# Inverse roots moved from GpSimd's power to ScalarE's square root and VectorE's reciprocal in three stages of a graph-and-expert layer

## The diff under test

Where GpSimd computed (variance + eps) to the power -0.5, ScalarE now takes the square root with eps as its bias, and VectorE the reciprocal. In the weight stage this puts two square roots at the end of ScalarE's program, and two reciprocals and two products into VectorE's. In the gather stage a square root goes between two of ScalarE's copies of a row tile and a reciprocal into `normal` on VectorE. In the light stage GpSimd keeps only the bias; the shift, two operations before, is one VectorE instruction; the square root's result and the x buffers become two and four; the loads run seven tiles ahead in place of five; and the steps stand in another order on ScalarE and VectorE.

```diff
@@ -20,8 +20,8 @@
...
 
-    def __init__(self, sem, n=1):
-        self.sem, self.n, self.credit = sem, n, 2 * n
+    def __init__(self, sem, n=1, ahead=2):
+        self.sem, self.n, self.credit = sem, n, ahead * n
 
@@ -146,8 +146,8 @@
...
 
-    def flow(name, n=1):
-        return Flow(sem(name), n)
+    def flow(name, n=1, ahead=2):
+        return Flow(sem(name), n, ahead)
 
@@ -318,6 +318,7 @@
...
         stats = S.sb("stats", [P, TILES, 6])
+        dev = S.sb("dev", [P, 2, TILES])
         st_a = S.sb("st_a", [P, TILES])
@@ -359,7 +360,8 @@
...
         s_stat = sem("s_stat")
-        s_pow = sem("s_pow")
+        s_root = sem("s_root")
+        s_dev = sem("s_dev")
         f_slot = flow("f_slot_a", 2)
@@ -436,15 +438,6 @@
...
 
-                ops = ((st_b, st_a, eps_c, ALU.add), (rs_all, st_b, mhalf, ALU.pow),
-                       (st_b, st_a, rs_all, ALU.mult), (st_b, st_b, rs_all, ALU.mult),
-                       (st_b, st_b, eps_c, ALU.add), (r2_all, st_b, mhalf, ALU.pow))
-                e.wait_ge(s_stat, 7)
-                for k, (o, a, b, op) in enumerate(ops):
-                    b = b.broadcast_to([P, TILES]) if b is eps_c or b is mhalf else b[:, :]
-                    e.tensor_tensor(o[:, :], a[:, :], b, op).then_inc(s_pow, 1)
-                    e.wait_ge(s_pow, k + 1)
-
                 e.wait_ge(s_padout, 16 * PADS)
@@ -501,6 +494,11 @@
...
                                      scale=gcol[:, c:c + 1] if folded[n] else 1.0).then_inc(s_hi, 1)
+                e.wait_ge(s_cons, 13)
+                e.wait_ge(s_stat, STATISTICS_OPS)
+                e.activation(dev[:, 0, :], st_a[:, :], ACT.Sqrt, bias=eps_c).then_inc(s_dev, 1)
+                e.wait_ge(s_root, 3)
+                e.activation(dev[:, 1, :], st_b[:, :], ACT.Sqrt, bias=eps_c).then_inc(s_dev, 1)
 
@@ -609,6 +607,14 @@
...
 
+                e.wait_ge(s_stat, STATISTICS_OPS)
+                e.wait_ge(s_dev, 1)
+                e.reciprocal(rs_all[:, :], dev[:, 0, :]).then_inc(s_root, 1)
+                e.wait_ge(s_root, 1)
+                e.tensor_tensor(st_b[:, :], st_a[:, :], rs_all[:, :], ALU.mult).then_inc(s_root, 1)
+                e.wait_ge(s_root, 2)
+                e.tensor_tensor(st_b[:, :], st_b[:, :], rs_all[:, :], ALU.mult).then_inc(s_root, 1)
+
                 e.tensor_scalar(pad_col_i[0:TILES, :], ps_e[0:TILES, 128:129], float(P - 1), None, ALU.add)\
@@ -618,6 +624,8 @@
...
                 e.wait_ge(s_cons, 13)
+                e.wait_ge(s_dev, 2)
+                e.reciprocal(r2_all[:, :], dev[:, 1, :]).then_inc(s_root, 1)
                 for c in range(C):
@@ -1529,13 +1537,14 @@
...
         f_qs, f_tq, f_qh, f_ql, f_po = flow("f_qs5"), flow("f_tq5"), flow("f_qh5"), flow("f_ql5"), flow("f_po5")
-        f_xnb, f_y, f_st, f_mv, f_rs = flow("f_xnb5"), flow("f_y5"), flow("f_st5"), flow("f_mv5"), flow("f_rs5", 2)
+        f_xnb, f_y, f_st, f_mv, f_rs = flow("f_xnb5"), flow("f_y5"), flow("f_st5"), flow("f_mv5"), flow("f_rs5")
+        f_dev = flow("f_dev5")
         f_u, f_tu, f_uh, f_ul, f_ph = flow("f_u5"), flow("f_tu5"), flow("f_uh5"), flow("f_ul5"), flow("f_ph5")
...
         flows = [f_from, f_pace, *g_in, f_hot, f_emm, f_add, x_in, xn_in, qs_in, xm_out, f_qs, f_tq, f_qh, f_ql, f_po,
-                 f_xnb, f_y, f_st, f_mv, f_rs, f_u, f_tu, f_uh, f_ul, f_ph, f_hb, f_hg, f_th, f_hh, f_hl, f_pf, f_sum,
-                 f_xm]
+                 f_xnb, f_y, f_st, f_mv, f_dev, f_rs, f_u, f_tu, f_uh, f_ul, f_ph, f_hb, f_hg, f_th, f_hh, f_hl,
+                 f_pf, f_sum, f_xm]
 
@@ -1599,18 +1608,8 @@
...
 
-                def root(m):
-                    e.wait_ge(f_mv.sem, f_mv.after(m))
-                    e.wait_ge(f_u.sem, f_u.after(m - 1))
-                    e.wait_ge(f_rs.sem, f_rs.after(m - 1))
-                    e.tensor_tensor(sc[:, :], mv[:, 1:2], eps_c, ALU.add).then_inc(f_rs.sem, 1)
-                    e.wait_ge(f_rs.sem, f_rs.after(m, 1))
-                    e.tensor_tensor(rs[:, :], sc[:, :], mhalf, ALU.pow).then_inc(f_rs.sem, 1)
-
                 def tile(m):
                     for k in range(STEPS):
-                        if k == 3:
-                            root(m)
                         gather(m * STEPS + k, k % 2)
@@ -1683,6 +1682,9 @@
...
                     e.activation(AH[:, :, :], PMT[:, :, :], ACT.Copy).then_inc(f_qh.sem, 1)
+                    e.wait_ge(f_mv.sem, f_mv.after(m))
+                    e.wait_ge(f_rs.sem, f_rs.after(m - 1))
+                    e.activation(sc[:, :], mv[:, 1:2], ACT.Sqrt, bias=eps_c).then_inc(f_dev.sem, 1)
                     e.wait_ge(f_tu.sem, f_tu.after(m))
@@ -1767,7 +1769,13 @@
...
 
+                def root(m):
+                    e.wait_ge(f_dev.sem, f_dev.after(m))
+                    e.wait_ge(f_u.sem, f_u.after(m - 1))
+                    e.reciprocal(rs[:, :], sc[:, :]).then_inc(f_rs.sem, 1)
+
                 def normal(m):
+                    root(m)
                     e.wait_ge(f_rs.sem, f_rs.after(m))
@@ -1827,31 +1835,33 @@
...
         Es = Scope()
-        XM = Es.two("XMp", [P, D])
+        XMS = 4
+        XM = [Es.sb(f"XMp{s}", [P, D]) for s in range(XMS)]
         Z = Es.two("Ze", [P, D])
...
         rs1 = Es.two("rs1", [P, 1])
-        sc1 = Es.sb("sc1", [P, 1])
+        sc1 = Es.two("sc1", [P, 1])
         nb1 = Es.two("nb1", [P, 1])
-        nb0 = Es.sb("nb0", [P, 1])
         PTZ = [Es.ps(f"PTZ{s}", [P, C, P]) for s in range(2)]
         PLG = [Es.ps(f"PLG{s}", [P, D]) for s in range(2)]
-        xm_in, x1_out, z_out = transfers("xm_in"), transfers("x1_out"), transfers("z_out")
+        xm_in = transfers("xm_in", credit=0, period=XMS)
+        x1_out, z_out = transfers("x1_out"), transfers("z_out")
         f_xb = flow("f_xb")
-        f_x1 = flow("f_x1")
+        f_x1 = flow("f_x1", 1, XMS)
         f_st1 = flow("f_st1")
         f_mv1 = flow("f_mv1")
-        f_rs1 = flow("f_rs1", 4)
+        f_rs1 = flow("f_rs1", 2)
+        f_dev1 = flow("f_dev1")
         f_z = flow("f_z")
...
         f_la = flow("f_la")
-        flows = [xm_in, x1_out, z_out, f_xb, f_x1, f_st1, f_mv1, f_rs1, f_z, f_tz, f_zh, f_zl, f_lg, f_la]
+        flows = [xm_in, x1_out, z_out, f_xb, f_x1, f_st1, f_mv1, f_dev1, f_rs1, f_z, f_tz, f_zh, f_zl, f_lg, f_la]
 
@@ -1865,13 +1875,15 @@
...
                     e.wait_ge(f_x1.sem, f_x1.after(t))
-                    e.dma_start(tile_rows(zx_d, t)[:, D:2 * D], agg[:, bass.ds(t * D, D)]).then_inc(x1_out.sems[s], 16)
+                    e.dma_start(zx_d.rearrange("(t p) d -> t p d", p=P)[bass.ds(t, 1), :, D:2 * D]
+                                .rearrange("t p d -> p (t d)"), agg[:, bass.ds(t * D, D)])\
+                        .then_inc(x1_out.sems[s % 2], 16)
 
...
                     e.wait_ge(f_z.sem, f_z.after(t))
-                    e.dma_start(tile_rows(zx_d, t)[:, 0:D], Z[s][:, :]).then_inc(z_out.sems[s], 16)
-
-                stages(e, TILES, (5, load_xm), (3, store), (1, store_z))
+                    e.dma_start(tile_rows(zx_d, t)[:, 0:D], Z[s % 2][:, :]).then_inc(z_out.sems[s % 2], 16)
+
+                stages(e, TILES, (7, load_xm), (3, store), (1, store_z), period=XMS)
                 for s in range(2):
@@ -1882,19 +1894,7 @@
...
 
-                def root(t, s):
-                    e.wait_ge(f_mv1.sem, f_mv1.after(t))
-                    e.wait_ge(f_z.sem, f_z.freed(t))
-                    e.wait_ge(f_rs1.sem, f_rs1.after(t - 1))
-                    e.tensor_tensor(sc1[:, :], mv1[s][:, 1:2], eps_c, ALU.add).then_inc(f_rs1.sem, 1)
-                    e.wait_ge(f_rs1.sem, f_rs1.after(t, 1))
-                    e.tensor_tensor(rs1[s][:, :], sc1[:, :], mhalf, ALU.pow).then_inc(f_rs1.sem, 1)
-                    e.wait_ge(f_rs1.sem, f_rs1.after(t, 2))
-                    e.tensor_tensor(nb0[:, :], mv1[s][:, 0:1], rs1[s][:, :], ALU.mult).then_inc(f_rs1.sem, 1)
-                    e.wait_ge(f_rs1.sem, f_rs1.after(t, 3))
-                    e.tensor_tensor(nb1[s][:, :], zeros[:, 0:1], nb0[:, :], ALU.subtract).then_inc(f_rs1.sem, 1)
-
-                stages(e, TILES, (2, bias), (0, root))
+                stages(e, TILES, (0, bias), period=XMS)
 
@@ -1924,6 +1924,11 @@
...
 
+                def deviation(t, s):
+                    e.wait_ge(f_mv1.sem, f_mv1.after(t))
+                    e.wait_ge(f_rs1.sem, f_rs1.freed(t))
+                    e.activation(sc1[s][:, :], mv1[s][:, 1:2], ACT.Sqrt, bias=eps_c).then_inc(f_dev1.sem, 1)
+
                 def normal_z(t, s):
@@ -1936,7 +1941,7 @@
...
 
-                stages(e, TILES, (2, normal_z), (-2, logits_of), (0, high_z))
+                stages(e, TILES, (0, high_z), (2, normal_z), (3, deviation), (-2, logits_of))
 
@@ -1951,20 +1956,30 @@
...
                     e.memset(pace[:, 2:3], 0.0)
-                    e.bn_stats(stats1[s][:, :], rows).then_inc(f_st1.sem, 1)
+                    e.bn_stats(stats1[s % 2][:, :], rows).then_inc(f_st1.sem, 1)
 
...
                     e.memset(pace[:, 0:1], 0.0)
```

(16 more changed lines are left out.)

## The computation

```python
def _layernorm(x, axis=-1, eps=1e-05):
    m = jnp.mean(x, axis=axis, keepdims=True)
    v = jnp.var(x, axis=axis, keepdims=True)
    return (x - m) / jnp.sqrt(v + eps)
...
xn = _layernorm(x)
# graph layer
agg = jax.ops.segment_sum(xn[dst], src, num_segments=N)
gnn = relu(xn @ self_w.T + self_b + agg @ neigh_w.T + neigh_b)
# mixing layer
sa = _flow_attention(layernorm(xn) * g1 + be1, Wq, bq, Wk, bk, Wv, bv, Wo, bo)
y = xn + sa
h = layernorm(y) * g2 + be2
mix = y + gelu(h @ W1 + b1) @ W2 + b2
# expert layer
x1 = x + gnn + mix
z = _layernorm(x1)
logits = z @ Wr + br            # top 2 of softmax over 8 experts
...
return x1 + experts(z)
```

## Where the time went without the edit

| | |
|---|---|
| time, median of 3 | 3356.68 us (3346.35 to 3356.74) |
| span of the profiled execution | 3350.8 us |
| busy share PE, DVE, ACT, POOL | 85%, 67%, 18%, 68% |
| light stage, 2605 to 2775 us: busy PE, DVE, ACT, POOL | 129.7, 103.3, 67.7, 134.0 us of 170 |
| light stage, 2640 to 2740 us: granted clock of TensorE, DMA share, rate | 0.50, 0.76, 258 GB/s |
| gather stage, 1491.2 to 2559.3 us: busy PE, DVE, ACT, POOL | 928.0, 793.7, 43.9, 796.3 us of 1068.1 |
| weight stage: the two POWs over 128x49 on GpSimd, at 174.8 and 184.3 us | 8.42 and 8.18 us |
| weight stage: VectorE's last wait, for TensorE's bias products, ends | 204.2 us |
| weight stage: last work of VectorE and of GpSimd ends | 220.2 and 220.4 us |

### Its profile

How to read it: one execution, slowest core, us unless ns; L and a number is a source line. 1 busy time by engine, 2 the same in 40 slices (tenths; PEclk the granted TensorE clock), 3 DMA queues, 4 the chain that set the end, 5 groups by cost and what they waited for, 6 DMA issues and landing times. The chain is left out here.

```text
span 3350.8 us, 49802 instructions
## 1 busy us (share of the span) xinstructions
PE 2842.3 (85%) x11444; PEld 1862.5 (56%) x11445; DVE 2230.0 (67%) x3560; ACT 601.4 (18%) x1069; POOL 2284.7 (68%) x2884
## 2 busy tenths in 40 slices
PE   5869999989888939968888988888888686799898
PEld 2438888745467727743433433343343584687687
DVE  9945555476576537857777777777776568566566
ACT  1003333201111113310000000000000343233233
POOL 0077777588888877757777777777777783565565
PEclk7979999999989969989999999999999556899999
DMA  2414444465566454447777767777777673576564
GB/s 101 132 50 154 154 150 153 145 217 198 206 211 215 164 204 132 134 149 217 220 212 218 219 209 218 213 223 212 217 224 181 216 256 100 175 260 230 163 196 145
DMA packets 283792, 619.17 MB, mean 185 GB/s; under 512 B 57671, under 2 KB 62800, under 8 KB 283625
## 3 DMA queue, kind: packets, MB, share of 16 engines
q0 software_dynamic: 120416, 316.67, 31.9%
q1 hardware_dynamic: 135656, 249.51, 21.9%
q10 hardware_dynamic: 27552, 51.39, 4.2%
HBM read 461.65 MB, written 161.39 MB: 186 GB/s over the span
## 5 line engine op out<-in xcount | busy, mean ns | idle before, releaser
L212 POOL DMA_INDIRECT rec_d<-rec,to x782 | 886.8, 1134 | 229.3 <-issue 226.0
L1598 POOL DMA_INDIRECT gathered<-y_d,from x834 | 793.4, 951 | 234.0 <-issue 219.6
L1629 PE MATMUL PA<-gathered,onehot 128*128 128x512 f32 x1668 | 831.2, 632 | 80.2 <-DMA gathered<-y_d,from 67.2
L1721 DVE TENSOR_TENSOR agg<-agg,PA 128x512 f32 x834 | 571.9, 686 | 222.8 <-PE PA L1629 145.8
L1629 PEld LDWEIGHTS PA<-gathered,onehot 128*128 128x128 f32 x1668 | 303.2, 198 | 517.8 <-issue 261.4
L1708 DVE TENSOR_TENSOR onehot<-PC,row_f 128x768 f32<-128x768 f32 x139 | 132.3, 952 | 82.5 <-PE PA L1629 82.5
L2433 DVE TENSOR_TENSOR ZLm<-PTZm,ZHm 128x512 fp32r<-128x512 f32 x112 | 77.4, 691 | 151.2 <-ACT ZHm L2411 151.2
L2366 PE MATMUL PHm<-e_hi,ZHm 128*128 x448 | 137.6, 307 | 4.8 <-DVE ZLm L2433 4.5
L2330 POOL DMA_INDIRECT ZX<-zx_d,from_m x112 | 111.0, 991 | 28.2 <-issue 19.3
L2366 PE MATMUL PHm<-e_hi,ZLm 128*128 x448 | 126.2, 282 | 0.0
L2366 PE MATMUL PHm<-e_lo,ZHm 128*128 x448 | 126.1, 281 | 0.0
(11 more groups left out here) (448 smaller groups left out, 6772.8 us busy)
## 6 DMA issues: line engine op xcount, KB each, us to landing
Qc<-q_d SPq DMA_DIRECT2D x14, 1792.0 KB, 17.1
Kc<-k_d SPq DMA_DIRECT2D x14, 1792.0 KB, 10.5
gathered<-y_d,from POOLq DMA_INDIRECT x834, 3.8
xn_d<-XN SPq DMA_DIRECT2D x49, 256.0 KB
q_d<-Q SPq DMA_DIRECT2D x49, 256.0 KB, 2.0
k_d<-K SPq DMA_DIRECT2D x49, 256.0 KB
v_d<-V SPq DMA_DIRECT2D x49, 256.0 KB, 2.0
XNc<-xn_d ACTq DMA_DIRECT2D x49, 256.0 KB, 5.6
```

Source lines behind the costliest of these rows:

```text
L212: e.indirect_dma_start(dest, bass.IndirectOffsetOnAxis(to[s][0:rows, j:j + 1], 0), rec[s][0:rows, 2 * j:2 * j + 2], None).then_inc(scat.se ...
L1598: e.indirect_dma_start(gathered[s][j][:, :], None, y_d, bass.IndirectOffsetOnAxis(from8[s][:, j:j + 1], 0))\
L1629: e.matmul(PA[j][:, :], onehot[s][:, j, :], gathered[s][j][:, :], start=True, stop=True)\
L1721: e.tensor_tensor(rows, rows, PA[j][:, :], ALU.add).then_inc(f_add.sem, 1)
```

## Forecast, written ahead of the run

GpSimd was taken to bound the light stage, with TensorE the next limit. From 3356.7 us, less 22 (light), less 2 (gather), plus 2 (weight), gives about 3334 us, between 3317 and 3350 us.

## Measured

The kernel now needs 0.9% less time.

The changed kernel took 3321.06 us (median of 4, 3316.0 to 3322.64) beside 3353.43 us for the kernel before (median of 4, 3346.35 to 3356.74). The ratio is 0.991, 95% interval 0.9898 to 0.9922, so 26 to 34 us faster. The spans of the two profiled executions, 3350.8 and 3320.1 us, differ by 30.7 us.

| from | to | before us | after us |
|---|---|---|---|
| start | first load of XNc (weight and projection stages) | 661.3 | 660.7 |
| first load of XNc | first cast of the edge table | 804.5 | 805.8 |
| cast of the edge table | first load of XMp (gather stage) | 1143.1 | 1135.5 |
| first load of XMp | first load of expert weights (light stage) | 167.1 | 143.3 |
| first load of expert weights | end | 574.8 | 574.8 |

What follows compares the result with a forecast made beforehand.

Steps and rivals of the forecast that it cites:

- GpSimd sets the light stage's pace: Light stage: a tile takes 3.0 us, GpSimd busy 2.7 us of it; moving the chain frees about 1.45 us a tile.
- The size of that term, 22 us: Light stage: 3.0 less 2.5 us over some 44 tiles, with TensorE at the lower clock the next limit, gives 22 us.
- Transfers might take a little: Light stage: the transfers' share would rise from 0.76 to about 0.92, so a little of the gain may be lost.
- A denser TensorE might get the higher clock: Light stage: with the higher clock granted, VectorE near 2.3 us would bind and the gain be about 31 us.
- The gather stage, 2 us: Gather stage: GpSimd's root lies inside a wait; VectorE's reciprocal costs 4 us in all; 2 us gained.
- The weight stage, 2 us lost: Weight stage: GpSimd free 18 us earlier, VectorE's end unchanged, new ScalarE round trip ahead of TensorE's bias products; 2 us lost.
- The rival, table loads that hold up the gather stage by 46 us: Gather stage: table loads and roots delay VectorE or TensorE 2 us in 23 row tiles; near 3380 us; slower: 0.06.

## Review

### Why the prediction was right, and where its steps were not

**GpSimd sets the light stage's pace: right, and the main cause of the gain.** Before, GpSimd was busy 2.7 of 3.0 us a tile, 1.27 us with the bias and the rest with the four instructions of the inverse root and the shift. With the root alone moved off it in that stage, two x buffers and the old order kept, the kernel took 3327.7 us beside 3346.2: 18.5 us gained. With four x buffers alone and the root left on GpSimd it took 3344.3 us, no gain that can be told from none. The whole of the light stage's edits took 3323.3 us: 23.0 us gained, so the new order and the buffers together add about 4.5 us to the move; with the new root they were not run apart.

Part of the chain was itself waiting, and the trace of the kernel before shows it (start, duration; GpSimd's last step of the shift beside VectorE's x1):

```profile
2690.20 0.68 DVE L1946 SCALAR_TENSOR_TENSOR agg<-agg,XMp 128x512 f32 x1
2690.25 0.68 POOL L1895 TENSOR_TENSOR nb<-zeros,nb 128x1 f32<-128x1 f32 x1
...
2693.20 0.68 DVE L1946 SCALAR_TENSOR_TENSOR agg<-agg,XMp 128x512 f32 x1
2693.29 0.64 POOL L1895 TENSOR_TENSOR nb<-zeros,nb 128x1 f32<-128x1 f32 x1
```

Of the 98 instructions that form the shift there, 54 took about 0.19 us. The other 44 took 0.42 to 0.73 us, and every one of them ended within 0.08 us of the end of an x1 instruction. That is 18.9 us over the 49 tiles, 0.38 us a tile, that GpSimd spent waiting for VectorE and that the prediction counted as work of the chain. It is the same meeting of the two engines, the other way round, that the move then brought to VectorE.

**The size of that term, 22 us: nearly right, but by luck, from a limit that was not the one that held.** The prediction took TensorE's 2.48 us a tile at the lower clock as the next limit. The stage became 23.8 us shorter, 22.4 us of it in the 48 tiles from the first x1 to the last. But with four of its twelve products a tile left out, TensorE fell from 98% to 68% busy and x1 was still made every 2.55 us (2.55 and 2.59 us with all products). TensorE only sets the tail, where 4 us went. The limit was VectorE, 99% busy with and without those four products. The prediction gave it 2.3 us a tile, counting the shift as a small instruction; it took 0.59 us, and VectorE's tile 2.55 to 2.59 us. That this came to lie 0.1 us from TensorE's 2.48 us is chance. The timeline of the changed kernel (start, duration) shows why the shift is long:

```profile
2673.03 1.27 POOL L1895 TENSOR_TENSOR XMp<-XMp,b_rows 128x512 f32<-128x512 f32 x1 [1.20 <-DMA XMp<-xm_d]
...
2673.81 0.50 DVE L1974 SCALAR_TENSOR_TENSOR nb<-mv,rs 128x1 f32<-128x1 f32 x1
...
2675.76 1.27 POOL L1895 TENSOR_TENSOR XMp<-XMp,b_rows 128x512 f32<-128x512 f32 x1 [1.47 <-DMA XMp<-xm_d]
...
2676.28 0.77 DVE L1974 SCALAR_TENSOR_TENSOR nb<-mv,rs 128x1 f32<-128x1 f32 x1
```

The shift has two inputs in on-chip memory and ends when GpSimd's bias ends: 2673.81 + 0.50 = 2674.31 against 2673.03 + 1.27 = 2674.30, and 2677.05 against 2677.03. So it is for all 40 shifts of the stage that took over 0.25 us, each within 0.08 us. With GpSimd's bias left out as well, the shift took 0.16 us and x1 came every 2.43 us. The Trainium skill, "SBUF — State Buffer", section "Who interferes with whom", says that a VectorE instruction with two SBUF inputs contends with a GpSimd instruction that reads SBUF. Its section "Summary: rules for kernel authors" adds that the one issued second waits until the first is done. The traces agree both ways, with the ends above.

**Transfers might take a little: they stand right behind.** The share rose from 0.76 to 0.89, near the forecast of 0.92. They look like the next limit once VectorE is eased: with half the router's products and GpSimd's bias left out, at 2.43 us a tile, a share of 0.94 and 317 GB/s, ScalarE waited for the store of an earlier Z before each tile. No run eased the transfers to show it.

**A denser TensorE might get the higher clock: it did not.** TensorE was busy 78.8 of 80 us in the light stage and the granted clock stayed at 0.50 (1.2 GHz), as before the change. The gain of 31 us that the prediction tied to it never arose.

**The gather stage, 2 us: neither shown nor refuted, the mechanism in the main right.** GpSimd's wait for VectorE's indices took over most of the root's time (64.7 us of waits and root before, 59.5 us after), as the prediction said. With this root moved alone the kernel took 3345.0 us beside 3346.2, no gain that can be told from none. Over the profiled executions the stage took 1135.4 to 1143.1 us with the old root (four of them, mean 1138.7) and 1132.7 to 1138.9 us with the new (six, mean 1135.0): 3.7 us, with ranges that overlap. Even these 3.7 us are not shown to be the root's, because the chips differ: on one chip the new root's stage took 1138.9 us beside 1135.4 to 1138.3 with the old, and four of the others, 1132.7 to 1136.5 us, come from another chip, for which there is no profile with the old root. So of the 7.6 us between the first two traces at least half is scatter, and what the root's move gives in this stage stays open.

**The weight stage, 2 us lost: wrong.** VectorE did end later, at 222.6 us where it had been 220.2, about half of it from a later x load. But the stage did not. Nor was GpSimd free 18 us earlier: its scatter began 13 us earlier (180.3 against 193.4 us), since it then had to wait for the records' places from VectorE. The end of the stage before:

```profile
212.03 5.83 POOL L212 DMA_INDIRECT rec_d<-rec,to  x1 [0.31 <-issue]
...
218.48 1.74 DVE L642 COPY bias_all<-ps_bias 128x1536 f32<-128x1536 f32 x1
219.42 0.96 POOL L212 DMA_INDIRECT rec_d<-rec,to  x1 [0.30 <-issue]
...
224.64 4.17 SPq L686 DMA_DIRECT2D X<-in_x_dram  x3
```

After:

```profile
220.86 1.74 DVE L650 COPY bias_all<-ps_bias 128x1536 f32<-128x1536 f32 x1
222.89 0.20 POOL L206 COPY to<-place_i 128x17 int32<-128x17 int32 x1 [21.25 <-POOLq L377]
...
224.10 3.67 SPq L694 DMA_DIRECT2D X<-in_x_dram  x3
```

Before, GpSimd's last scatter ended at 220.38 us and the next stage's first load stood 4.3 us behind it. After, GpSimd had been idle for 21 us, and the load followed VectorE's end by 1.5 us. The other profiled executions agree: with the old weight stage the load stood 4.3 us behind the last scatter in all five, though VectorE's end moved between 220.2 and 221.6 us; with the new one it stood 1.5 us behind VectorE's end in all five. So GpSimd's scatter had held the stage's end. The step that failed was to read two instructions that end together at 220 us as one limit, without what the scatter still has in flight. The load came at 224.5 to 224.8 us with the old stage (mean 224.7) and at 222.5 to 224.3 us with the new (mean 223.6), about 1 us gained; up to the first load of XNc the means are 661.3 and 660.2 us. The first pair of executions shows 0.5 us, and four of the five with the new stage come from another chip, so that the stage lost nothing is shown, and the size of its gain is not.

**The rival, table loads that hold up the gather stage by 46 us: did not come.** ScalarE's busy time rose from 42.7 to 102.7 us in 1040 us of that stage, but it had waited most of it, and the reload for Gelu ran while it would have waited for VectorE:

```profile
2020.09 0.29 ACT L1687 ACTIVATE sc_f<-mv_f,consts 128x1 f32<-128x1 f32 x1 [11.19 <-DVE mv_f L1764]
2028.65 0.60 ACT L1690 ACTIVATE AH<-PM 128x512 fp32r<-128x512 f32 x1 [8.26 <-PE PM L1645]
2029.26 1.28 ACT L1692 ACT_TABLE_LOAD   x1
2039.88 0.42 ACT L1692 ACTIVATE place_i<-place_i 128x256 f32<-128x256 f32 x1 [9.34 <-DVE place_i L1787]
```

The Trainium skill, "ScalarE: Activation LUTs", section "What ACT_TABLE_LOAD costs", gives about 1283 ns for a load; the trace agrees with 1.28 us. The same sentence of the Trainium skill adds about 1380 ns for a drain at each switch, which does not show here: in the weight stage the load ran from 175.40 to 176.68 us, and the square root started at 176.69. In the light stage, from 2632 to 2712 us, no table load shows, and the square roots took 279 ns each.

**The sum.** With the weight and gather parts together the kernel took 3341.1 us beside 3345.6, 4.5 us gained (0.7 to 6.4), and the light stage's part alone gained 23.0 us: 27.5 us, where the whole change gained 32.4 us and, run again, 30.3 us (ratio 0.9913, 0.9894 to 0.9932). The rest lies within the intervals. The forecast of 22 us was short by the other two stages, whose terms it had let cancel (2 us gained, 2 us lost), and by 1 to 2 us in the light stage.

### What to carry to other kernels

Where a helper engine runs both a wide instruction and a chain of tiny ones for each tile, add up the chain: here four one-column instructions cost more than the 512-column bias (1.55 us against 1.27, some 0.4 of it waiting for VectorE), and moving them gained 18.5 us where the extra buffers alone gained nothing that the times could show. Before pricing the next limit, put the moved instruction beside what will run at the same time: a one-column VectorE instruction with two inputs on chip took 0.16 us alone and 0.59 us in the mean with GpSimd's bias in the same stage. Look in the trace for short instructions that end together with a long one of the other engine: they were waiting. A stage whose length varies by 8 us between executions with the same code in it can't be read from one pair of traces; compare its length over all runs that share its code, and on the same chip. When two engines end a stage together, ask which of them the next stage's first instruction follows at a fixed distance.

### What the runs showed of the hardware that was not expected

- TensorE's granted clock was 0.50 (1.2 GHz) in the 80 us of the light stage in which it was busy 98% with 128-column transposes and 16-column products, and the same in the other three executions where it was as busy.
- The shift on VectorE took 124 to 1008 ns for the same one column (506 in the middle), and 125 to 161 ns with GpSimd idle. With the old order of steps, where it falls beside the bias less often, its mean was 189 ns, but x1 then came only every 2.68 us: a short shift by itself did not make the stage shorter.
- Just before the end of the weight stage one of GpSimd's 17 scatter instructions took 5.83 us, where the others take about 1 us. It came in all five executions with the old weight stage (5.17 to 5.84 us) and in none of the five with the new, where the scatter starts 13 us earlier and the longest took 1.17 us. Its cause was not looked for.
